# A graph, attention and expert block: its opening re-ordered over queues and engines

### What does this kernel compute?

```python
xn = _layernorm(x, axis=-1)                       # x: 1250 x 512
# graph part: h = prelu(xn @ lin_W.T + lin_b, lin_a); then two layers of
#   agg = segment_sum(h[src], dst); prelu(h + agg, W1); W2; batch norm; relu
x = x + _L0_gnn_ref(xn, edge_index, ...) + _L0_mix_ref(xn[None], ...)[0]
# mix: q, k, v = xn @ w_qkv; softmaxes of q and k; context = k^T v; out = q context w_out; layer norm
x = x + _L0_ffn_ref(_layernorm(x, axis=-1)[None], ...)[0]   # experts merged by a gate, layer norm
```

### What does the change do?

x and the first weight are loaded by one queue, in the order pair 0, weight, pairs 1, 2, 3, 4. ScalarE normalises pairs 0 and 1 and GpSimd pairs 2 to 4. VectorE rounds the first quarter of the first weight and ScalarE the other three. The reciprocal of a pair stands apart from its statistics. The source tile comes from one conversion to an integer and one correction. TensorE transposes the next pair between the third and the fourth block of each product chunk, and ScalarE works in half chunks. `high_weight("k")` stands behind the low halves of the last pair.

```diff
--- before.py
+++ after.py
@@ -30,6 +30,7 @@
 P = 125
 T = N // P
 P16 = P // 16 * 16
+POOL_NORM = 2
 KB = D // 128
 FB = F // 128
 CH = 2 * P
@@ -263,6 +264,7 @@
         heads_lt = r2[0:NWIN, 1100:1100 + COLS]
         iota_i = r2[0:P, 1500:1500 + WK + NWIN].bitcast(I32)
         src_tile = r2[0:P, 2200:2200 + COLS]
+        tile_i = r2[0:P, 4100:4100 + COLS].bitcast(I32)
         first = r2[0:NWIN, 2800:2802]
         lin_neg = r2[:, 3000:3000 + KB * CH].rearrange("p (m n) -> p m n", m=KB)
         first_i = r2[0:NWIN, 2802:2803].bitcast(I32)
@@ -360,8 +362,10 @@
         def _(sp):
             load_x(sp, 0)
             sp.dma_start(stage[:, :], dram["w_lin"]).then_inc(got_w, 16)
+            load_x(sp, 1)
             load_x(sp, 2)
             sp.dma_start(cols[:, :], dram["cols"]).then_inc(got_cols, 16)
+            load_x(sp, 3)
             load_x(sp, 4)
             for lo, hi in ((0, P16), (P16, P)):
                 sp.dma_start(ints[lo:hi], dram["edges"][lo:hi]).then_inc(got_edges, 16)
@@ -488,20 +492,23 @@
                 mm_.then_inc(full[family], 1)
 
             pe.wait_ge(consts, 1)
-            for g in range(HT):
+            def flip_pair(g):
                 for t in (2 * g, 2 * g + 1):
                     pe.wait_ge(ln_done, t + 1)
                     flip_tile_to_t("x", "xn", xn_nat, t)
-                if g:
-                    wait_done(pe, "x", "xn", 2 * g)
-                    for m in range(KB):
-                        pe.wait_ge(lin_low, m + 1)
-                        product("lin", KB * (g - 1) + m, m, weight("lin"), m, xn_t, slice((g - 1) * CH, g * CH))
-
-            pe.wait_ge(firsts, 1)
-            nc.tensor.matmul(ps[0:1, 7, 0:NWIN], first[:, 1:2], ident[0:NWIN, 0:NWIN], start=True, stop=True).then_inc(firsts_row, 1)
-            wait_done(pe, "x", "xn", T)
-            product_chunk("lin", weight("lin"), xn_t, J - 1, slice((J - 1) * CH, N))
+
+            flip_pair(0)
+            for j in range(J):
+                wait_done(pe, "x", "xn", 2 * j + 2)
+                for m in range(KB):
+                    pe.wait_ge(lin_low, m + 1)
+                    product("lin", KB * j + m, m, weight("lin"), m, xn_t, slice(j * CH, (j + 1) * CH))
+                    if m == 2 and j + 1 < J:
+                        flip_pair(j + 1)
+                    if m == 2 and j + 1 == J:
+                        pe.wait_ge(firsts, 1)
+                        nc.tensor.matmul(ps[0:1, 7, 0:NWIN], first[:, 1:2], ident[0:NWIN, 0:NWIN], start=True, stop=True
+                                         ).then_inc(firsts_row, 1)
 
 
             wait_weight(pe, "k")
@@ -703,9 +710,6 @@
         @block.scalar
         def _(act):
             nc.scalar.preload_act_table(ACT.Sqrt)
-            for pair in (1, 3):
-                load_x(act, pair)
-
             def split_weight(name):
 
                 i = WEIGHTS.index(name)
@@ -751,10 +755,10 @@
                 nc.scalar.activation(quarter(wslot[:, 0, 0].rearrange("p k n -> p (k n)"), m), quarter(stage[:, :], m), ACT.Copy,
                                      scale=S_W).then_inc(lin_high, 1)
 
-            def lin_chunk(j):
+            def lin_blocks(j, blocks):
 
                 chunk = slice(j * CH, (j + 1) * CH)
-                for m in range(KB):
+                for m in blocks:
                     wait_full(act, "t", "lin", KB * j + m)
                     if j:
                         act.wait_ge(lin_out, KB * (j - 1) + m + 1)
@@ -762,27 +766,31 @@
                     nc.scalar.activation(gnn_t[:, m, chunk], bank("t", m), ACT.Relu, bias=col("lin_b", m), scale=S_XW
                                          ).then_inc(free["t", "act"], 1)
 
+            def normalize_pair(g):
+                act.wait_ge(norm_ready, TURN["xn"] + g + 1)
+                for t in (2 * g, 2 * g + 1):
+                    normalize(xn_nat, x, t)
+
             act.wait_ge(consts, 1)
             deviations(0, 2, TURN["xn"], scaled=1)
-            high_lin(0)
+            normalize_pair(0)
+            for t in range(2):
+                high_tile_t("xn", xn_t, t)
+            for m in range(1, KB):
+                high_lin(m)
             deviations(2, 4, TURN["xn"] + 1, scaled=1)
-            high_tile_t("xn", xn_t, 0)
-            high_lin(1)
-            high_tile_t("xn", xn_t, 1)
-            high_lin(2)
-            high_lin(3)
-            for g in range(1, HT):
-                if g + 1 < HT:
-                    deviations(2 * g + 2, 2 * g + 4, TURN["xn"] + g + 1, scaled=1)
-                for t in (2 * g, 2 * g + 1):
-                    high_tile_t("xn", xn_t, t)
-                if g == 1:
-                    act.wait_ge(got_cols, 16)
-                    act.wait_ge(lin_neg_ready, 1)
-                if g == HT - 1:
+            normalize_pair(1)
+            act.wait_ge(lin_neg_ready, 1)
+            for j in range(J):
+                lin_blocks(j, (0, 1))
+                if j + 2 < HT:
+                    deviations(2 * j + 4, 2 * j + 6, TURN["xn"] + j + 2, scaled=1)
+                if j + 1 < HT:
+                    for t in (2 * j + 2, 2 * j + 3):
+                        high_tile_t("xn", xn_t, t)
+                lin_blocks(j, (2, 3))
+                if j == J - 2:
                     nc.scalar.preload_act_table(ACT.Exp)
-                lin_chunk(g - 1)
-            lin_chunk(HT - 1)
             split_weight("q")
             with act.Fori(0, J) as j:
                 for m in range(KB):
@@ -1061,11 +1069,26 @@
             def deviation_of(g):
                 dve.wait_ge(got_x[g], 32)
                 pair_statistics(x, g)
-                dve.wait_ge(std_ready, TURN["xn"] + g + 1)
-                nc.vector.reciprocal(rstd[0:P, 2 * g:2 * g + 2], std[0:P, 2 * g:2 * g + 2]).then_inc(norm_ready, 1)
+
+            def reciprocal_of(g):
+                if g < POOL_NORM:
+                    normalizer(2 * g, 2 * g + 2, TURN["xn"] + g)
+                else:
+                    dve.wait_ge(std_ready, TURN["xn"] + g + 1)
+                    nc.vector.reciprocal(rstd[0:P, 2 * g:2 * g + 2], std[0:P, 2 * g:2 * g + 2]).then_inc(norm_ready, 1)
+
+            def high_lin(m):
+                dve.wait_ge(got_w, 16)
+                then(nc.vector.tensor_scalar(quarter(wslot[:, 0, 0].rearrange("p k n -> p (k n)"), m), quarter(stage[:, :], m),
+                                             S_W, None, ALU.mult))
+
+            def low_pair(g):
+                for t in (2 * g, 2 * g + 1):
+                    low_tile_t("xn", xn_t, t)
 
             def low_lin(m):
-                dve.wait_ge(lin_high, m + 1)
+                if m:
+                    dve.wait_ge(lin_high, m)
                 low(quarter(wslot[:, 0, 1].rearrange("p k n -> p (k n)"), m), quarter(stage[:, :], m),
                     quarter(wslot[:, 0, 0].rearrange("p k n -> p (k n)"), m), S_W).then_inc(lin_low, 1)
 
@@ -1078,11 +1101,13 @@
                                                    gnn_t[:, m, chunk], ALU.mult, ALU.add).then_inc(lin_out, 1)
 
             deviation_of(0)
+            reciprocal_of(0)
+            high_lin(0)
+            low_lin(0)
+            low_pair(0)
             deviation_of(1)
-            low_lin(0)
-            low_tile_t("xn", xn_t, 0)
             low_lin(1)
-            low_tile_t("xn", xn_t, 1)
+            reciprocal_of(1)
             low_lin(2)
             low_lin(3)
             dve.wait_ge(got_cols, 16)
@@ -1090,17 +1115,16 @@
                                     ).then_inc(lin_neg_ready, 1)
             dve.wait_ge(lin_neg_ready, 1)
             deviation_of(2)
-            low_tile_t("xn", xn_t, 2)
-            low_tile_t("xn", xn_t, 3)
+            low_pair(1)
+            reciprocal_of(2)
             deviation_of(3)
             lin_chunk(0)
-            low_tile_t("xn", xn_t, 4)
-            low_tile_t("xn", xn_t, 5)
+            reciprocal_of(3)
+            low_pair(2)
             deviation_of(4)
             lin_chunk(1)
-            low_tile_t("xn", xn_t, 6)
-            low_tile_t("xn", xn_t, 7)
-            high_weight("k")
+            reciprocal_of(4)
+            low_pair(3)
 
             def prelu(phase, base, src, neg, alpha, done):
 
@@ -1118,16 +1142,16 @@
 
 
             dve.wait_ge(got_edges, 64)
-            then(nc.vector.tensor_scalar(src_tile, ints[:, 0, :], float(P), None, ALU.is_ge))
-            for h in range(2, T):
-                then(nc.vector.scalar_tensor_tensor(src_tile, ints[:, 0, :], float(P * h), src_tile, ALU.is_ge, ALU.add))
+            then(nc.vector.tensor_scalar(tile_i, ints[:, 0, :], 1 / P, -0.496, ALU.mult, ALU.add))
+            then(nc.vector.scalar_tensor_tensor(src_tile, tile_i, -float(P), ints[:, 0, :], ALU.mult, ALU.add))
+            then(nc.vector.scalar_tensor_tensor(src_tile, src_tile, float(P), tile_i, ALU.is_ge, ALU.add))
             dve.wait_ge(iotas, 1)
             nc.vector.scalar_tensor_tensor(keys[:, 0:COLS], ints[:, 1, :], float(T), src_tile, ALU.mult, ALU.add)
```

(6 more changed lines are left out.)

### What does the profiler show before the change?

The page is one execution under the profiler, slowest core; times in us unless marked ns, Lnnn a source line. Parts: engine busy times, 40 slices in busy tenths (PEclk is TensorE's granted clock), DMA queues, the critical chain, the costliest instruction groups (busy, mean ns, idle before and its releaser), DMA issues.

```text
span 593.4 us, 11554 instructions
## 1 busy us (share of the span) xinstructions
PE 497.3 (84%) x3899; PEld 392.1 (66%) x3899; DVE 363.6 (61%) x737; ACT 229.4 (39%) x516; POOL 196.7 (33%) x159
## 2 busy tenths in 40 slices
PE   1890799999889889999999967999999699866750
PEld 0780678766546756679988956898889488535530
DVE  3659678758888376464276443214763654499794
ACT  2552322273413332224346365212553677203431
POOL 4683210044510210025955500003451000465873
PEclk9995879999879999999999979999999589887985
DMA  8402010010020010020000200000202940000022
GB/s 238 149 1 72 4 68 2 1 43 29 1 72 1 21 53 1 1 75 0 0 1 1 71 0 3 2 0 7 116 0 71 390 181 2 0 2 0 0 80 92
DMA packets 5006, 27.45 MB, mean 46 GB/s; under 512 B 796, under 2 KB 921, under 8 KB 3304
## 3 DMA queue, kind: packets, MB, share of 16 engines
q1 hardware_dynamic: 4660, 25.90, 12.5%
q10 hardware_dynamic: 308, 1.02, 0.6%
HBM read 24.36 MB, written 2.56 MB: 45 GB/s over the span
## 4 chain that ended last, share of the span: by engine, by line
PE 61%; DVE 20%; ACT 7%; POOL 6%; issue 4%; DMA 1%; ACTq 0%; DVEq 0%; SPq 0%; POOLq 0%
PE ps L435 36%; PE ps L576 14%; PE ps L422 4%; DVE stage L1359 4%; PE ps L486 2%; POOL late L1449 2%; DVE stat L1042 2%; PE ps L476 1%; POOL r L1510 1%; PE ps L419 1%; DVE r L1123 1%; ACT r L875 1%; DMA x<-in_x 1%; DVE qsum L1172 1%; DVE r L1166 1%
## 5 line engine op out<-in xcount | busy, mean ns | idle before, releaser
L435 PE MATMUL ps<-r,wslot 128*128 128x250 f16 x840 | 103.2, 286 | 10.0 <-DVE wslot L1021 5.1
L435 PE MATMUL ps<-late,wslot 128*128 x960 | 104.8, 269 | 0.8 <-ACT ohs L849 0.8
L1458 POOL TENSOR_TENSOR wslot<-stage,wslot 128x2048 f16<-128x2048 f32 x9 | 36.8, 4085 | 207.1 <-ACT wslot L714 133.5
L435 PEld LDWEIGHTS ps<-r,wslot 128*128 128x128 f16 x840 | 86.8, 104 | 24.0 <-DVE wslot L1021 5.9
L435 PEld LDWEIGHTS ps<-late,wslot 128*128 128x128 f16 x960 | 92.2, 97 | 13.1 <-issue 3.3
L576 PE MATMUL ps<-late,r 125*128 (+1 forms) x800 | 90.0, 274 | 4.9 <-issue 3.7
L576 PEld LDWEIGHTS ps<-late,r 125*128 125x128 f16 x800 | 78.4, 99 | 14.7 <-issue 5.9
L435 PE MATMUL ps<-wslot,r 128*125 128x512 f16 x300 | 74.1, 402 | 8.0 <-DVE r L1402 4.9
L1021 DVE SCALAR_TENSOR_TENSOR late<-ps,late 128x250 f32 (+2 forms) x60 | 29.9, 507 | 64.9 <-ACT late L882 55.3
L435 PEld LDWEIGHTS ps<-wslot,r 128*125 128x125 f16 (+1 forms) x300 | 42.1, 145 | 33.2 <-issue 14.2
L721 ACT ACTIVATE late<-ps 125x500 f16<-125x500 f32 (+1 forms) x25 | 14.7, 588 | 93.7 <-PE ps L422 93.7
(11 more groups left out here) (158 smaller groups left out, 732.3 us busy)
## 6 DMA issues: line engine op xcount, KB each, us to landing
late<-in_tv SPq DMA_DIRECT2D x2, 4096.0 KB, 17.6
out<-r SPq DMA_DIRECT2D x10, 250.0 KB
stage<-in_w_up SPq DMA_DIRECT2D x2, 1024.0 KB, 4.9
stage<-in_w_down SPq DMA_DIRECT2D x2, 1024.0 KB, 4.8
x<-in_x SPq DMA_DIRECT2D x3, 448.0 KB
stage<-in_w_lin SPq DMA_DIRECT2D x1, 1024.0 KB, 10.7
stage<-in_w_k SPq DMA_DIRECT2D x1, 1024.0 KB, 5.0
stage<-in_w_q SPq DMA_DIRECT2D x1, 1024.0 KB, 4.7
```

The source lines that it names most:

```text
L435: last = nc.tensor.matmul(out, stat_(hs, b), mov(hm, b), start=start and n == 0, stop=stop and n == 3 * blocks - 1)
L1458: nc.gpsimd.tensor_tensor(wslot[:, i % SLOTS, 1].rearrange("p k n -> p (k n)"), stage[:, :], wslot[:, i % SLOTS, 0].rearrange("p k n -> p ...
```

### How long did it take before?

| | |
|---|---|
| time before, median of 3 | 597.02 us (596.97 to 597.75) |
| profiled execution, its time | 595.26 us |
| its span | 593.4 us |
| TensorE matmuls busy | 497.3 us, 84% |
| VectorE busy | 363.6 us, 61% |
| ScalarE busy | 229.4 us, 39% |
| GpSimd busy | 196.7 us, 33% |
| chain that ended last | TensorE 61%, VectorE 20%, ScalarE 7%, GpSimd 6% |

### What happened to the run time?

Change in run time: -2.4%.

| | before | changed |
|---|---|---|
| median | 597.0 us (595.12 to 597.75, 4 runs) | 581.71 us (577.83 to 583.02, 4 runs) |
| ratio, 95% interval | | 0.9756 [0.9727, 0.9786] |
| timed again beside the experiments | 596.32 us (7 runs) | 579.97 us (577.38 to 583.46, 4 runs), 0.9741 [0.9693, 0.9790] |
| span of the profiled execution | 593.4 us | 579.7 us |
| TensorE, VectorE busy | 497.3, 363.6 us | 496.0, 362.3 us |

The engines do nearly the same work; it stands closer together. The change is 15.3 us faster.

A forecast was written before the change was run, and what follows sets the result against it. In the opening TensorE was taken as bound by GpSimd's normalising, then a long VectorE queue. The terms 15 + 2 - 2.5 - 1 were given as about 13.5 to 17 us, taken as 15.5: 581.5 us, range 577 to 587.

The forecast's parts named there:

- The first product starts about 6 us earlier, and little of that is kept by itself: Opening: ScalarE takes the first four tiles from GpSimd, first product near 13 us, about 6 us earlier, credited only in part.
- The last chunk starts near 43 us, 15 us earlier, because three passes replace nine and the chunks start earlier: Hole behind product chunk 3: a shorter VectorE queue starts the last chunk near 43 us instead of 58.4, 15 us gained.
- The loss of 2 to 3 us at the firsts vector: Inside the last chunk: k split's 4.08 us VectorE block falls before the firsts vector TensorE waits for, 2 to 3 us lost.
- 2 us more come back by the clock if the hole closes: Products behind the hole: TensorE fell to the 1.2 GHz level there; 2 us return if the hole closes.
- q's subtraction will hit the windows, 0 to 2 us: Windows: the q split's block of VectorE remains but hits them, and ScalarE may wait for q's load; 0 to 2 us lost.
- The rest only starts earlier: Everything behind the opening: it just begins earlier, used in taking 15.5 us as the gain.
- The forecast slower case: Last chunk again waits behind VectorE's queue, both 4 us split blocks land where TensorE had no idle time: 605 us; slower 0.02.

### Why was the prediction right, and where its reasoning was not?

The total was right: 15.3 us faster were measured (597.0 to 581.71 us), 15.5 forecast. That it came so near is partly luck: the terms of the forecast (15 for the last chunk, 2 for the clock, 2.5 lost at the firsts vector, 1 at the windows) add up to 13.5, the other 2 us had no term, and several terms were off in either direction. The main cause is VectorE's queue ahead of the last chunk of the first product. In the kernel before TensorE idled 14.35 us there. With k's rounding and the nine source-tile passes put back, and all else of the change kept, the kernel took 593.73 us, 0.9978 of before: nearly the whole gain was gone. With these two alone on the old opening it took 588.33 us, 8.0 us under before. With TensorE's wait for the firsts vector (25 counts that VectorE makes from the edges, and that the windows need) moved into the last chunk besides, the old opening came to 0.9805 of before, 3.6 us less again; the new loads, normalising and transposes bring the last 3 to 4.

- *The first product starts about 6 us earlier, and little of that is kept by itself.* It started 7.2 us earlier (11.78 us), the fourth chunk, the one ahead of the hole, ended 4.35 us earlier. The reason given, ScalarE in GpSimd's place for the first four tiles, is a third of it: with GpSimd normalising all tiles the first product started at 14.09 us, so 4.9 us came with the new loads and TensorE's new order, by which the first product no longer stands behind the second pair's transposes. Without the two parts of VectorE's queue, the placing of k's rounding and the three passes, this turned into a longer hole (15.42 us) and a gain of 1.5 us. Right in kind.
- *The last chunk starts near 43 us, 15 us earlier, because three passes replace nine and the chunks start earlier.* It started at 42.58, so the figure held, but the cause given for it is the step that failed. Putting nine passes back moved the last chunk by only 2.9 us and cost about 5 us (585.5 us). What weighed most was named only as a cost: *high_weight behind the last low halves loses 2 to 3 us, as GpSimd's subtraction then stands in front of the firsts vector.* Putting the rounding of k back ahead moved the last chunk by 7.8 us and took 588.21 us, about 7 us more. In the kernel before VectorE waited 4.72 us for GpSimd to have k scaled, rounded for 1.23 us, and stood 3.7 us in GpSimd's subtraction; these 9.7 us stood in VectorE's queue ahead of the last chunk, and moving the rounding takes them out. The 4.08 us of the subtraction had been read as a detail of the long comparison row, and the 4.72 us of idle time ahead of the rounding not at all.
- *The loss of 2 to 3 us at the firsts vector.* In the changed kernel TensorE waits for it only 0.80 us, since the wait now stands behind three quarters of the last chunk, which run beside the blocked VectorE. With the wait ahead of that chunk again it idled 9.54 us and the kernel took 585.5 us, against 580 to 582. So this term was over-sized: 0.80 us in place of 2 to 3.
- *2 us more come back by the clock if the hole closes.* Over-sized: 0.6 us came back. The hole shrank to 3.08 us, and 36 products of the last chunk still took 5.68 us (granted clock 0.72), against 4.01 us at the 2.4 GHz level: 1.7 us are still lost, of the 2.3 us (8.88 less 6.60) lost before. Where TensorE idled only 0.16 us, in the old opening with both parts and the wait inside the chunk, the same 36 took 4.01 us.
- *q's subtraction will hit the windows, 0 to 2 us.* Right in kind. It had stretched an instruction of the first window to 4.03 us before the change too. In one profile of the changed kernel (581.46 us) it stretched the one-hot pass to 4.61 us, and from the last chunk to the first window 2.5 us were lost against before (15.8 us earlier, then 13.3). In another (577.38 us) it came 0.54 us too late to block that pass, and 1.1 us were gained (16.2 us earlier, then 17.3).
- *The rest only starts earlier.* Right for these two profiles: 475.9 us from the maxima of k, the reduction behind the last k product, to the end before, 475.2 after. A second profile of the changed kernel has 473.9, and with k's rounding ahead again it is 479.0, so this part varies by more than the forecast allowed for; the cause of that was not looked into.

The forecast slower case did not come about: TensorE waits 3.08 us ahead of the last chunk in place of 14.35. Its other half did: both subtractions still block VectorE, and part of it fell beside running products.

The changed parts do not add up one by one, and how the last 3 to 4 us divide between the loads, ScalarE's normalising and the transposes inside the chunks stays open: with GpSimd normalising all tiles the time was 583.09 us, with an interval (0.9710 to 0.9828) that covers the 0.9727 to 0.9786 of the changed kernel's first timing.

### What carries over to other kernels?

Before you count the instructions in a queue that holds up another engine, add up what it waits for in it: an instruction that needs a third engine's result (here k's scaling) puts that engine's lateness into everything behind it. Work that nobody needs soon goes behind the last thing that somebody waits for, and a wait on the result that is now later goes as deep into the waiting engine's work as it can. An earlier start upstream is worth almost nothing until the queue that ends last is shortened (here 1.5 us); then it counts (3 to 4 us).

### What did the runs show of the hardware?

While GpSimd subtracts 128x2048 elements (4.06 to 4.21 us), a VectorE instruction can be held to the end of it, the smallest too, and the profile shows the wait as busy time: a cast of 125x25 elements took 4.05 us (0.16 us when not beside it), `offsets` on one partition of 16 elements 4.02 us (0.15), a one-hot pass 4.61 us (0.83). GpSimd's scaling of q (1.90 us) did the same to a correction, 2.10 us in place of 0.47. Not every instruction is held: one that reads a product from PSUM, the memory that TensorE writes (`r<-ps,r`, 125x512), started 0.54 us behind the start of a subtraction and took 0.69 us, and 0.68 us where none ran.

The Trainium skill, "SBUF — State Buffer", section "🔬 SBUF: two separate sides", has the two engines take a shared port pair by an exclusive lock, VectorE for an instruction in a two-port mode or with two inputs in SBUF (the latter only against a GpSimd instruction that reads SBUF), so that the one that "starts first gets the pair for the whole instruction". By that rule the traces agree: the one-hot pass, with two inputs in SBUF, took its usual 0.83 us when it started 0.54 us ahead of the subtraction, and 4.61 us when it started 0.13 us behind.

At the first window the two orders differ by 4.0 us (57.50 against 61.51), at the maxima of k by 2.8, in the whole time by 4.1. The eight timed executions of the changed kernel lie in two groups, 577.38 to 577.83 us (three) and 581.46 to 583.46 us (five), and the one profiled in each group shows one of the two orders. That the order makes the groups was not shown, and one profile speaks against it: with GpSimd normalising all tiles the four executions lie in two groups as well (580.0 and 580.8, 585.4 and 586.3 us), the profiled one is in the upper, and in it the one-hot pass is ahead of the subtraction, as it is with nine passes put back, at 581.21 us.

TensorE's products slowed down behind idle time, but not in proportion to it. The 36 products ahead of the firsts vector took 4.01 us after 0.16 us of idle time (granted clock 1.00 through them, the 2.4 GHz level), 5.68 after 3.08, 5.63 after 10.57 and 6.45 after 15.42. So three quarters of a hole closed gave back little of the clock here.
